# A product tile moved from one PSUM bank to two SBUF buffers, and the freed bank given to a second accumulator

**Profiler page.** The page is one execution under the profiler, slowest core; times in us unless marked ns, Lnnn a source line. Parts: engine busy times, 40 slices in busy tenths (PEclk is TensorE's granted clock), DMA queues, the critical chain, the costliest instruction groups (busy, mean ns, idle before and its releaser), DMA issues.

```text
span 1333.3 us, 21690 instructions
## 1 busy us (share of the span) xinstructions
PE 1244.8 (93%) x5752; PEld 989.2 (74%) x5752; DVE 1162.7 (87%) x3489; ACT 856.3 (64%) x2765; POOL 992.5 (74%) x958
## 2 busy tenths in 40 slices
PE   0079999999999999999999999999999999999997
PEld 0047777888778877787778887788777877788876
DVE  1269999889998899989998999988999799988981
ACT  0237777657766687657766677756876577666772
POOL 7758868886788868886788867888588775555562
PEclk9999999999999999999999999999999999999998
DMA  7652422223222242213222232222422132211000
GB/s 215 174 122 70 88 82 68 69 58 76 67 57 70 63 97 70 67 42 64 89 75 63 60 74 73 61 60 68 96 69 69 43 64 81 72 61 62 7 1 1
DMA packets 146064, 95.54 MB, mean 72 GB/s; under 512 B 110720, under 2 KB 119478, under 8 KB 145510
## 3 DMA queue, kind: packets, MB, share of 16 engines
q1 hardware_dynamic: 134788, 89.01, 24.1%
q0 software_dynamic: 9984, 2.58, 2.3%
q10 hardware_dynamic: 1168, 2.56, 0.5%
HBM read 86.43 MB, written 10.79 MB: 73 GB/s over the span
## 4 chain that ended last, share of the span: by engine, by line
PE 70%; DVE 17%; issue 5%; POOL 3%; ACT 3%; DMA 2%; SPq 0%; DVEq 0%; POOLq 0%
PE p_y L926 17%; PE p_y L927 16%; PE p_y L928 16%; DVE scaled_y L624 12%; PE p_cross_top L838 5%; PE p_cross_top L827 4%; POOL emb L465 3%; PE p_x L905 2%; PE p_x L906 2%; PE p_x L907 2%; DVE prod_low L581 2%; DVE prod L569 2%; ACT scaled_y L696 1%; PE p_cross_top L862 1%; ACT x_diag L705 1%
## 5 line engine op out<-in xcount | busy, mean ns | idle before, releaser
L624 DVE SCALAR_TENSOR_TENSOR scaled_y<-p_y,x0R,scaled_y 128x128 f32<-128x128 f32 x2944 | 802.5, 338 | 75.8 <-PE p_y L928 44.0
L696 ACT ACTIVATE scaled_y<-p_y,x0R 128x128 f32<-128x128 f32 x2048 | 584.0, 383 | 177.2 <-PE p_y L928 169.4
L926 PE MATMUL p_y<-w_high,x_high 128*128 128x512 f32 (+1 forms) x1280 | 553.7, 433 | 12.5 <-DVE scaled_y L624 9.5
L927 PE MATMUL p_y<-w_low,x_high 128*128 128x512 f32 (+1 forms) x1280 | 499.4, 390 | 0.0
L928 PE MATMUL p_y<-w_high,x_low 128*128 128x512 f32 (+1 forms) x1280 | 499.1, 390 | 0.0
L465 POOL DMA_INDIRECT emb<-in_tbl,ids_sb x273 | 270.5, 991 | 78.9 <-issue 67.9
L926 PEld LDWEIGHTS p_y<-w_high,x_high 128*128 128x128 f32 x1280 | 241.4, 189 | 115.2 <-DVE scaled_y L624 55.7
L928 PEld LDWEIGHTS p_y<-w_high,x_low 128*128 128x128 f32 x1280 | 240.9, 188 | 51.6
L927 PEld LDWEIGHTS p_y<-w_low,x_high 128*128 128x128 f32 x1280 | 242.6, 190 | 47.9
L674 ACT ACTIVATE prod_high<-prod 128x512 fp32r<-128x512 f32 (+2 forms) x224 | 134.8, 602 | 220.9 <-DVE prod L569 219.7
L475 POOL TENSOR_TENSOR scaled_y<-scaled_y 128x512 f32<-128x512 f32 x128 | 170.1, 1329 | 107.6 <-ACT scaled_y L696 106.0
(11 more groups left out here) (58 smaller groups left out, 757.4 us busy)
## 6 DMA issues: line engine op xcount, KB each, us to landing
pair_b<-x_twice SPq DMA_DIRECT2D x32, 702.0 KB
pair_b<-x_twice SPq DMA_DIRECT2D x32, 468.0 KB
pair_a<-x_twice SPq DMA_DIRECT2D x32, 234.0 KB
pair_b<-x_twice SPq DMA_DIRECT2D x32, 234.0 KB
x_twice<-emb SPq DMA_DIRECT2D x64, 78.0 KB, 3.8
emb<-in_tbl,ids_sb POOLq DMA_INDIRECT x273
pair_b<-x_twice SPq DMA_DIRECT2D x32, 88.0 KB
x_rows<-emb_df ACTq DMA_DIRECT2D x8, 312.0 KB, 2.2
```

The lines of the kernel that those rows point to most:

```text
L624: dve.scalar_tensor_tensor(total, p_y[k % YBANKS][:, i * P:(i + 1) * P], x0R[:, UG * g + u, f:f + 1], total, ALU.mult, ALU.add).then_inc(s ...
L696: last = act.activation(scaled_y[:, n % RING, a, i, :], p_y[k % YBANKS][:, i * P:(i + 1) * P], ACT.Copy, scale=x0R[:, UG * g + u, BF * b + ...
L926: pe.matmul(bank, x1_high[:, g % 2, columns], high, start=True, stop=False)
L927: pe.matmul(bank, x1_high[:, g % 2, columns], low, start=False, stop=False)
```

**Timings so far.**

| | before |
|---|---|
| median of 3 runs | 1335.09 us (1333.97 to 1335.99) |
| profiled execution, its time and its span | 1335.09 us, 1333.3 us |
| granted TensorE clock, mean | 0.997 |
| TensorE matmul busy | 1244.8 us, 93% |
| VectorE busy | 1162.7 us, 87% |
| GpSimd busy | 992.5 us, 74% |
| ScalarE busy | 856.3 us, 64% |
| ScalarE's copy of `prod` in `high`, mean of one | 602 ns |
| chain that ended last | TensorE 70%, VectorE 17% |

**Reference program.**

```python
e = jnp.stack([tbl_f[ids[:, f]] for f in range(39)], axis=1)      # b, 39, 16
x0 = xk = e
for W in (f0, f1, f2):
    z = einsum('bfd,bgd->bfgd', x0, xk).reshape(b, f * g, d)
    xk = einsum('bpd,pm->bmd', z, W)                              # m = 128
    outs.append(xk)
h = concatenate([sum(concatenate(outs, axis=1), axis=-1), dense_ctx], axis=1)
h = maximum(h @ W_top1 + b_top1, 0.0)
h = maximum(h @ W_top2 + b_top2, 0.0)
y = h @ W_top3
```

**Modification.**

`prod` becomes an SBUF tile of two buffers, used in turn. With two buffers `form` waits for the `low` before the last one. In the first group VectorE now forms step t before it does `low` of step t - 1. The bank that `prod` had goes to `p_top`, which no longer shares with `p_cross`, and `contract` loses its wait for the top network. The contractions of groups 1 and 2, the diagonal tiles, the last layer and the top network get other places in the schedule.

```diff
-    CONTRACT_AT = ((2, 8, 14, 20), (68, 72, 76, 80), (88, 92, 97, 102), (122, 128, 134, 140))
-    X0R_COPY_AT = 92
+    CONTRACT_AT = ((2, 8, 14, 20), (56, 62, 68, 74), (82, 88, 94, 100), (122, 128, 134, 140))
+    X0R_COPY_AT = 84
     HALVES = 2
     L3_FIELDS = 4
-    L3_AT = tuple(23 + 2 * i for i in range(-(-F // L3_FIELDS)))
-    TOP1_AT, TOP2_AT, TOP3_AT = (47, 48, 50, 51), (57, 59), 65
-
-    DIAG_AT = ((22, 25, 28, 31), (81, 82, 83, 84), (104, 106, 108, 110), (142, 144, 147, 149))
+    L3_AT = tuple(26 + 2 * i for i in range(-(-F // L3_FIELDS)))
+    TOP1_AT, TOP2_AT, TOP3_AT = (50, 51, 53, 54), (61, 63), 70
+
+    DIAG_AT = ((22, 25, 28, 31), (75, 76, 77, 79), (101, 102, 104, 105), (142, 144, 147, 149))
...
+        prod = sb("prod", [P, 2, N])
...
-        prod = ps("prod", [P, N])
-        p_cross = p_top = ps("p_cross_top", [P, N])
+        p_cross = ps("p_cross", [P, N])
+        p_top = ps("p_top", [P, N])
...
-                wait(dve, low_ready, n)
+                wait(dve, low_ready, n - 1)
...
-                dve.tensor_tensor(prod[0:r, :], other, one[0:r, :], ALU.mult).then_inc(prod_ready, 1)
+                dve.tensor_tensor(prod[0:r, n % 2, :], other, one[0:r, :], ALU.mult).then_inc(prod_ready, 1)
...
-                whole, high = prod[0:r, :], prod_high[0:r, n % 2, :].bitcast(fp32)
+                whole, high = prod[0:r, n % 2, :], prod_high[0:r, n % 2, :].bitcast(fp32)
...
             for t in range(T1):
                 form(0, 0, t)
-                low(0, 0, t)
+                if t:
+                    low(0, 0, t - 1)
+            low(0, 0, T1 - 1)
             x1_in(0, 0)
...
-                act.activation(prod_high[0:r, n % 2, :], prod[0:r, :], ACT.Copy).then_inc(high_ready, 1)
+                act.activation(prod_high[0:r, n % 2, :], prod[0:r, n % 2, :], ACT.Copy).then_inc(high_ready, 1)
...
-                        for of in range(GRP):
-                            if t in DIAG_AT[of]:
-                                diag(c, of, DIAG_AT[of].index(t))
+                        if t in DIAG_AT[g]:
+                            diag(c, g, DIAG_AT[g].index(t))
...
-                    pe.wait_ge(top_evac, top_use(c, 0))
                     pe.matmul(p_cross[:, 0:J * FB], x2T[:, g % 2, u, :],
```

**Estimate beforehand.** VectorE was taken to bound chunk 0 and each later chunk's second half, TensorE the last-layer and top-network stretches. Added `low` time of 34.5 us, less 2 us for scheduling, gave 1367 us, 8 times in 10 between 1343 and 1386.

**Effect.** New time over old: 1.0096, so slower.

| | before | after |
|---|---|---|
| median | 1334.62 us (1333.97 to 1335.99, 4 runs) | 1348.17 us (1344.33 to 1349.23, 4 runs) |
| ratio, 95% interval | | 1.0096 (1.0079 to 1.0113) |
| profiled span | 1333.3 us | 1346.8 us |
| VectorE busy | 1162.7 us | 1180.9 us |
| GpSimd busy | 992.5 us | 1059.0 us |

A forecast was written before the change was run, and what follows sets the result against it.

The forecast's parts named there:

- The mechanism: Layer 1 steps: two SBUF sources collide with GpSimd's additions; after the change `low` has two, as `form` already has.
- The price of one: Each `low` should then cost what `form` costs, 967 - 677 ns, so 0.29 us more.
- its sum: Steps on VectorE's path: chunk 0 8.1 us, chunks 1 to 6 24.4 us, last chunk 2.0 us, together 34.5 us.
- The step that failed: Steady state of layer 1: no term for `prod`'s second buffer; forming ahead was considered only at the start.
- The schedule: Splitting `p_cross` from `p_top` and spreading contractions moves TensorE work of which little is waited for; 2 us off.
- The start: Forming one step ahead hides about 3.5 us of ScalarE's copies, but VectorE waited for `pair_a` anyway; counted as nothing.

**Why the prediction missed the size.**

The forecast was slower, 1367 us, between 1343 and 1386. The kernel did get slower and 1348.17 us lies inside the range, but it lost 13.5 us where 32 were forecast.

**What caused the outcome.** Layer 1 works in steps of two VectorE operations: `form` makes a tile of products out of two SBUF tiles, and `low` subtracts the rounded copy from it. With `prod` in SBUF, `low` has two SBUF sources as well, and each of the two can be held up by an addition of GpSimd. Moving `prod` to one SBUF buffer, and nothing else, cost 28.6 us (1363.7 us, ratio 1.0206). Giving it a second buffer brought that down to +9.1 us (1343.6 us). Splitting the bank and starting a step ahead changed no more than the intervals allow (+7.9 us). The new schedule added 5.7 us, to +13.5. So the loss is 7.9 to 9.1 us from `prod` in two SBUF buffers, and 5.7 us from the schedule. The first part lies mainly in one stretch, from five blocks before a chunk's start to block 35. There `form` and `low` of chunk 2 take 13.3 us in all with two SBUF buffers instead of 11.5, and the stretch 39.97 us instead of 39.20; it grew by 0.4 to 0.8 us in each of chunks 1 to 6. The other three stretches of chunk 2 stayed within 0.11 us of before. Chunk 0 with the start lost 2.1 us, and one stretch of chunk 6 lost 1.9 us.

**The mechanism, right.** I had read that two SBUF sources collide with GpSimd's additions, from the times of `form` (677 to 2214 ns) and `low` (668 to 692 ns) in the kernel before. With `prod` in one SBUF buffer and GpSimd's additions cut to 8 elements, `form` stayed between 673 and 693 ns and `low` between 671 and 706 ns. The Trainium skill states the rule, on the page "SBUF — State Buffer", section "Who interferes with whom": a VectorE instruction with two SBUF inputs contends with a GpSimd instruction that reads SBUF; one with at most one SBUF input, outside the modes that use two ports, does not. The traces agree: `low` with one source in PSUM never took more than 692 ns, with two sources in SBUF up to 2314 ns.

**The price of one, near; its sum, near by luck.** The forecast was 0.29 us more for each `low`, 34.5 us on the path. With one SBUF buffer the mean of `low` rose from 676 to 941 ns, by 0.27 us, and the kernel lost 28.6 us. But the forecast had held `form` fixed, and its mean fell from 973 to 895 ns. It had also put the whole cost of a later chunk, 14 x 0.29 = 4.1 us, into the chunk's second half, and none into the first, where the last layer and the top network keep TensorE full. In chunk 2 the second half grew by 1.5 us and the first by 2.5, 3.9 us together, so two errors of the sum cancelled in part. The rows it went by did not tell the two engines apart: between 200 and 240 us, read as VectorE full with 39.37 of 40 us, TensorE was busy 39.27 us. The seventh `low` of each group, which had also been priced at 0.29 us, hardly changed (733 to 741 ns), and chunk 0 lost 4.0 us where 8.1 were forecast.

**The step that failed: what the second buffer gives back.** The prediction looked at the two buffers only at the start of the kernel and gave them nothing in the steady state. The second buffer gave 19.5 us. In the schedule there is one place in each group where `form` follows `low` directly. With one buffer it waited for `low` to end and started 0.70 us after `low` had; with two, 0.60 us. That is 0.10 us in each of 31 groups, at most 3.1 us. The larger part is that what comes after meets GpSimd in another order: `form` and `low` together were busy 401.2 us with one buffer and 382.8 us with two (368.5 before). In the stretch from block 115 to 155 they take 11.7 us with one buffer and 11.0 with two (11.2 before), mostly by one `low` that took 1.52 us and now takes 0.72. The stretch itself fell from 37.15 to 36.23 us. A second effect is in the stretch from block 35 to 75: with one buffer TensorE's contractions waited 4.9 us in all, in 6 places, for the top network's last evacuation by ScalarE to free the shared bank. With two buffers that wait was gone although the bank was still shared, and the stretch fell from 43.30 to 42.25 us, which is what it took before.

**The schedule, wrong in sign.** I took 2 us off for it; it cost 5.7. Putting the last layer and the top network back alone changed nothing (1348.4 us); putting the contractions back alone gave 4.9 us (1343.8 us). The stretch from block 35 to 75 is one in which TensorE has no idle moment, in either kernel. The new schedule puts 4 contractions there instead of 2, and four more fields of the last layer, and the stretch grew from 42.24 to 44.50 us. The fields had left the stretch before, which fell by as much as they cost, 1.6 us (39.97 to 38.38 us). The contractions came from the stretch behind, which has 4 instead of 6. With the fields in their new places, moving the contractions cost 0.52 us in the stretch they came to (43.98 to 44.50 us) and gave back 0.32 us in the one they left (36.81 to 36.49 us). The larger part of their cost is in the stretch after that, from block 115 to 155, in which no contraction moved: it grew by 0.39 us (36.24 to 36.63 us), and there one `form` took 1.37 us instead of 0.98. An addition of GpSimd was running in both kernels, for 0.47 us when that `form` began instead of 0.87 us, so more of it was left to wait for. The prediction had no term for that. I had named the stretch from block 35 to 75 as TensorE's myself and not asked which of the moved pieces cross its border.

**The start, right.** `x1_low` of the first group came at 79.23 us instead of 82.24, 3 us earlier, and then VectorE waited for the DMA of `pair_a` until 89.11 us (88.50 before):

```profile
79.23 0.69 DVE L591 TENSOR_TENSOR x_low<-p_x,x_high 128x512 fp32r<-128x512 f32 x1 [1.22 <-ACT x_high L684]
79.84 0.68 DVE L594 TENSOR_REDUCE r_part<-p_x 128x32 f32<-128x512 f32 x1
89.11 0.69 DVE L570 TENSOR_TENSOR prod<-pair_b,pair_a 128x512 f32<-128x512 f32 x1 [8.59 <-DMA pair_a<-x_twice]
```

The idle time grew from 4.97 to 8.59 us and took the whole gain. The next group's `x1_low` then came at 121.00 us, 2.1 us later than before, so no gain of the start was left.

**What stays open.** That the order of the two engines turned round is shown in the timelines; that it is the whole of the 19.5 us is not, since the wait and its knock-on on ScalarE and TensorE were not changed apart. GpSimd's additions were cut small in the kernel with one SBUF buffer alone, so that the 7.9 to 9.1 us left with two buffers are collisions is read from the trace and not from a run. That the longer `form` from block 115 to 155 is the reason for the contractions' cost there rests on the equal size of the two.

**What to carry to other kernels.**

Moving an operand from PSUM to SBUF can cost more than its own instruction's best time shows: look for the spread of another instruction with two SBUF sources beside GpSimd's work, here 677 to 2214 ns, and price both instructions together, because when one began to collide here the other collided less. A wait of 0.1 us ahead of such an instruction can decide who is first, and cost or save 0.8 us further on; so a second buffer that seems to save nothing on one engine is worth a run of its own. Before moving side work in a static schedule, mark which stretches each engine bounds, and count which pieces cross a border. Measure the stretches where nothing moved too: here one of them held more than half of what moving the contractions cost.

**What the runs showed of the hardware.**

- Where a VectorE operation with two SBUF sources and a GpSimd addition met, mostly the second to start paid. `low` starting 0.31 us into a running addition took 1.52 us instead of 0.67; an addition starting 0.30 us into `low` took 1.57 us instead of 1.29. The Trainium skill ("SBUF — State Buffer", "Who interferes with whom") says that issue order decides who blocks, and these rows agree. Each lost nearly what the other had left to run: the addition had 0.98 us left and `low` lost 0.85, `low` had 0.42 us left and the addition lost 0.28.
- The longest operations are an exception by their recorded starts. They began inside a GpSimd DMA issue that had an addition right behind it, and waited for the addition although it started after them. The 2314 ns maximum of the changed kernel is such a case; there were 18 of 1.89 to 2.17 us with one SBUF buffer. The same operations inside an issue without an addition right behind it took 0.67 to 0.69 us.

```profile
433.15 0.95 POOL L466 DMA_INDIRECT emb<-in_tbl,ids_sb  x1 [0.30 <-issue]
433.65 2.31 DVE L582 TENSOR_TENSOR prod_low<-prod,prod_high 128x512 fp32r<-128x512 f32 x1
434.11 1.30 POOL L476 TENSOR_TENSOR scaled_y<-scaled_y 128x512 f32<-128x512 f32 x1
```

- GpSimd's issue of an indirect DMA also took longer beside a `form` that had started just ahead of it: 1.44 us at 682.88 us, against 0.95 for the one before. The other way round there was no loss: `low` at 691.54 us, inside such an issue from 690.94 us, took 0.67 us.
- ScalarE's copy of `prod` took 632 ns in the median out of SBUF (598 out of PSUM). VectorE's idle time for that copy did not grow (6.1 us before, 4.7 us with one SBUF buffer).
